# A two-layer graph network on one core: entity tiles of 125 with the shift rows inside them, and edge flags written as fp8 by VectorE

**Trace summary.** How to read it: one execution, slowest core, us unless ns; L and a number is a source line. 1 busy time by engine, 2 the same in 40 slices (tenths; PEclk the granted TensorE clock), 3 DMA queues, 4 the chain that set the end, 5 groups by cost and what they waited for, 6 DMA issues and landing times.

```text
span 1688.3 us, 29882 instructions
## 1 busy us (share of the span) xinstructions
PE 1532.3 (91%) x12636; PEld 577.2 (34%) x12775; DVE 929.9 (55%) x1543; ACT 1168.0 (69%) x1107; POOL 334.5 (20%) x543
## 2 busy tenths in 40 slices
PE   2039999999999999999999999999999999989995
PEld 1012222222222222222222222222222229989995
DVE  7576556675766577567555765766574004223223
ACT  1019898989889898989898989898898980000000
POOL 2522222231223122222222231223120000000000
PEclk7569999999999999999999999999999999999997
DMA  6799898897979797979797888889794315968760
GB/s 176 141 221 212 164 193 162 151 168 157 177 150 189 154 187 151 195 147 188 149 201 147 167 157 163 170 150 190 146 174 122 119 50 182 358 227 276 233 229 19
DMA packets 117015, 291.69 MB, mean 173 GB/s; under 512 B 11088, under 2 KB 11152, under 8 KB 116624
## 3 DMA queue, kind: packets, MB, share of 16 engines
q0 software_dynamic: 73728, 201.36, 63.4%
q1 hardware_dynamic: 40368, 84.07, 14.3%
q10 hardware_dynamic: 2784, 4.29, 0.7%
HBM read 350.34 MB, written 73.47 MB: 251 GB/s over the span
## 4 chain that ended last, share of the span: by engine, by line
PE 69%; issue 20%; DMA 3%; ACT 3%; POOL 2%; ACTq 1%; DVE 1%; POOLq 0%; SPq 0%; DVEq 0%
PE ps L857 29%; PE ps L860 16%; PE ps L829 14%; PE ps L835 9%; DMA edges<-edge 2%; ACTq L704 1%; ACT prob L675 1%; ACT ps L665 1%; POOL off L343 1%; POOL off L348 1%; PE ps L807 1%; PE ps L819 1%; ACT accT L691 1%; DMA rows<-partT 0%; PE ps L890 0%
## 5 line engine op out<-in xcount | busy, mean ns | idle before, releaser
L675 ACT ACTIVATE prob<-ps,t_lo 128x1024 f32<-128x1024 f32 x512 | 568.5, 1110 | 88.6 <-PE ps L835 88.1
L665 ACT ACTIVATE ps<-s_bc,t_hi 128x1024 f32<-128x1024 f32 x512 | 572.7, 1119 | 52.7 <-issue 24.1
L857 PE MATMUL ps<-prob,ent 128*64 128x512 f32 x2048 | 553.2, 618 | 3.4
L860 PE MATMUL ps<-prob,ones 128*32 128x256 f32 x4096 | 327.5, 391 | 0.0
L358 POOL DMA_DIRECT2D edges<-edge x256 | 141.4, 552 | 915.1 <-DVE edge L447 915.1
L452 DVE TENSOR_TENSOR best<-best,off 128x2048 bf16<-128x2048 bf16 x256 | 311.1, 1215 | 0.0
L829 PE MATMUL ps<-off,negbig 128*128 128x512 bf16 x886 | 279.3, 384 | 25.8 <-issue 24.0
L442 DVE TENSOR_SCALAR off<-adjb,code 128x1024 bf16<-128x1024 bf16 x512 | 248.2, 525 | 60.6 <-PE ps L835 57.5
L921 PE MATMUL ps<-adjb,off 128*128 128x129 f16 x4096 | 240.6, 222 | 11.2 <-issue 11.2
L921 PEld LDWEIGHTS ps<-adjb,off 128*128 128x128 fp8e4 x4096 | 238.9, 99 | 11.9 <-issue 11.8
L860 PEld LDWEIGHTS ps<-prob,ones 128*32 128x32 f32 x4096 | 80.6, 108 | 416.3 <-issue 416.3
(11 more groups left out here) (113 smaller groups left out, 409.4 us busy)
## 6 DMA issues: line engine op xcount, KB each, us to landing
adjb<-adj_t POOLq DMA_DIRECT2D x256, 512.0 KB, 12.0
edges<-edge POOLq DMA_DIRECT2D x256, 256.0 KB, 10.0
off<-edges SPq DMA_DIRECT2D x64, 1024.0 KB, 7.0
s_bc<-s_row SPq DMA_DIRECT2D x8, 512.0 KB, 7.9
x_d<-x SPq DMA_DIRECT2D x8, 260.0 KB, 6.9
adjb<-x_d SPq DMA_DIRECT2D x8, 260.0 KB, 4.9
off<-ent_t SPq DMA_DIRECT2D x1, 2048.0 KB, 7.8
off<-x_t SPq DMA_DIRECT2D x1, 2048.0 KB, 12.1
```

The lines of the kernel that those rows point to most:

```text
L665: A.activation(score[t % 2], s_bc[:, bass.ds((b % 2) * IB, IB)], ACT.Relu, scale=REST, bias=t_hi[:, bass.ds(jt, 1)]).then_inc(relu_in, 1)
L675: A.activation(prob[:, t % 2, :], score[t % 2], ACT.Exp, bias=t_lo[:, bass.ds(jt, 1)]).then_inc(prob_in, 1)
L857: M(ps[h * F:(h + 1) * F, 4, :], ent[:, jt, :], prob[:, t % 2, h * HALF:(h + 1) * HALF], start=fresh and t == 0, stop=True, skip_group_che ...
L860: ins = M(ps[r * GROUP:(r + 1) * GROUP, 5, 0:QUART], ones[:, 0:GROUP], prob[:, t % 2, r * QUART:(r + 1) * QUART], start=fresh and t == 0, ...
```

**Timings so far.**

| what | value |
|---|---|
| time, median of 3 (lowest to highest) | 1688.34 us (1688.12 to 1688.43) |
| the profiled execution | 1690.13 us, its span 1688.3 us |
| TensorE busy | 1532.3 us (91%) |
| ScalarE busy | 1168.0 us (69%) |
| VectorE busy | 929.9 us (55%) |
| GpSimd busy | 334.5 us (20%) |
| adjacency load (int32 to bf16) | 256 issues, 12.0 us to landing |
| edge store (bf16 to fp8) | 256 issues, 10.0 us to landing |

**Task.**

```python
# layer 0: 8192 items, 8192 entities, 64 features, adj is 8192 x 8192 int32 (0 or 1, 0.2% ones)
scores = (x @ W @ a1)[:, None] + (ent @ W @ a2)[None, :]
e = where(scores > 0, scores, 0.2 * scores)
e = where(adj > 0, e, -9e15)
h = softmax(e, axis=1) @ ent + x
x = layernorm(x + elu(h))
# layer 1
a = (adj == 1)
x1 = a @ x / a.sum(1)
x = layernorm(x + concat([x1, x]) @ weight + bias)
```

**Modification.** The entities are laid out as 66 tiles of 125 partitions in place of 64 of 128. The three rows that this frees at the bottom of each `off` tile hold the shift's three parts, and the weights of the mask matmul, `negrow`, have ones in those three rows, so that one pair of matmuls adds mask and shift together; a DMA broadcasts the rows into the tiles of a unit before it is used. There are 528 tiles and 264 pairs. `off` becomes a ring of 24 pairs, `prob` has four buffers, the units of the first block have 5, 7, 9 and 12 pairs and all others 17 or 16. The item scores come from a matmul with a transposed x instead of a product and a tree of additions on GpSimd. `edge` is fp8, VectorE writes it so, and its store is a copy of 16-bit words. Layer 1 has 4224 matmuls in groups of 6 tiles. `by_vector` is False everywhere.

```diff
+J = 125
+JT = 66
+RING = 24
+ESLOTS = 4
+PROBS = 4
+UNITS = [(0, k0, k1) for k0, k1 in ((0, 5), (5, 12), (12, 21), (21, BP))]
+UNITS += [(b, k0, k1) for b in range(1, BLOCKS) for k0, k1 in ((0, 17), (17, BP))]
-        edge = sb("edge", [P, PAIRS, PW], BF16)
+        edge = sb("edge", [P, ESLOTS, PW], FP8)
...
+            def place_rows(u):
+                sp.wait_ge(partT_in, u + 1)
+                if u:
+                    sp.wait_ge(rows_ld, rows_due(u - 1))
+                sp.dma_start(rowst[J:P, :].rearrange("k (t p) -> k t p", p=P), partT[:, :]).then_inc(rowst_ld, 16)
+                sp.wait_ge(rowst_ld, 16 * (u + 1))
+                for q, n in slot_runs(u):
+                    sp.dma_start(off[J:P, slot(q):slot(q) + n * PW].rearrange("k (t i) -> k t i", i=IB),
+                                 rowst[J:P, :].unsqueeze(1).to_broadcast([3, n * PAIR, IB])).then_inc(rows_ld, 16)
...
-                pool.dma_start(edges[q].bitcast(FP8), edge[:, q % PAIRS, :]).then_inc(edge_st[q % PAIRS], 16)
+                pool.dma_start(edges[q], edge[0:J, q % ESLOTS, :].bitcast(I16)).then_inc(edge_st[q % ESLOTS], 16)
...
-                    V.tensor_scalar(edge[:, k, :], adjb[:, q % SLOTS, :], 1.0, None, ALU.is_equal).then_inc(pair_done, 1)
+                V.tensor_scalar(edge[0:J, q % ESLOTS, :], a, 1.0, None, ALU.is_equal,
+                                saturate=False).then_inc(edge_in, 1)
...
-                A.activation(score[t % 2], s_bc[:, bass.ds((b % 2) * IB, IB)], ACT.Relu, scale=REST,
-                             bias=t_hi[:, bass.ds(jt, 1)]).then_inc(relu_in, 1)
+                A.activation(score[g % 2][0:J], s_bc[0:J, b % 2, :], ACT.Relu,
+                             bias=t_hi[0:J, jt:jt + 1]).then_inc(relu_in, 1)
...
                 for h in range(2):
-                    M(score[t % 2][:, h * HALF:(h + 1) * HALF], negbig[:, :],
-                      off[:, bass.ds((o % RING) * (OCT * IB) + t * IB + h * HALF, HALF)],
-                      start=False, stop=True, skip_group_check=True)
-                for h in range(2):
-
-                    g = h * GROUP
-                    ins = M(score[t % 2][:, h * HALF:(h + 1) * HALF], onesr[g:g + 3, :],
-                            rows[g:g + 3, c, :], start=False, stop=True,
-                            skip_group_check=True)
-                ins.then_inc(score_in, 1)
+                    ins = M(score[g % 2][:, h * HALF:(h + 1) * HALF], negrow[:, :],
+                            off[:, at + h * HALF:at + (h + 1) * HALF], start=False, stop=True, skip_group_check=True)
+                ins.then_inc(score_in, 1)
...
+                    if u + 1 < U and t == n - (4 if early else 10):
+                        turn_best(u + 1)
+                    if u + 1 < U and t == n - (2 if early else 7):
+                        turn_parts(u + 1)
+                    if t + 1 == n and u + 1 < U:
+                        pe.wait_ge(rows_ld, rows_due(u + 1))
+                    if g + 1 < G:
+                        add(g + 1)
```

More of the change, by code:

```diff
@@ L45 @@
 IT = IB // P
+TILES = N // P
+J = 125
+JT = 66
+JLAST = N - (JT - 1) * J
 PAIR = 2
[L47 to L53, removed]
-SLOTS = 6
-PAIRS_ALL = OCTS * PAIRS
-NONE2 = 0x3F803F80
-PW = PAIR * IB
+PW = PAIR * IB
+BP = JT // PAIR
+TOTAL = BLOCKS * BP
+RING = 24
+SLOTS = 6
+ESLOTS = 4
+LEAD = 21
+PROBS = 4
+GROUP = 3
+GROUPS = BP // GROUP
 FE = F + 1
@@ L60 @@
 XU = 2 * F + 1
+HALF = 512
+HT = HALF // P
+QUART = IB // 4
+COL = 32
 BIG = float(2 ** 30)
@@ L65, with first_pair, pairs_of, opens @@
 CODE0 = 130.0
+NONE2 = 0x3F803F80
 LO = 2048.0
 EPS = 1e-5
[L68 to L78, removed]
+VEC_EVERY = 6
+UNITS = [(0, k0, k1) for k0, k1 in ((0, 5), (5, 12), (12, 21), (21, BP))]
+UNITS += [(b, k0, k1) for b in range(1, BLOCKS) for k0, k1 in ((0, 17), (17, BP))]
+U = len(UNITS)
+def first_pair(u):
+    return UNITS[u][0] * BP + UNITS[u][1]
+def pairs_of(u):
+    return UNITS[u][2] - UNITS[u][1]
+def opens(u):
+    return UNITS[u][1] == 0
+def closes(u):
+    return UNITS[u][2] == BP
+def by_vector(g):
+    return False
+def vector_relus(g):
+    return sum(by_vector(n) for n in range(g + 1))
+def scalar_relus(g):
+    return g + 1 - vector_relus(g)
+def tiles_ready(b):
+    return JT if b == BLOCKS - 1 else (b + 1) * IB // J
+def gnn_program(nc, x_t, xT, adj_t, ent_t, w_t, a_col, wt1, bias1, out):
+    s_row = nc.dram_tensor("s_row", (1, N), F32, kind="Internal").ap()
+    edges = nc.dram_tensor("edges", (TOTAL, J, PW // 2), I16, kind="Internal").ap()
+    x16_d = nc.dram_tensor("x16_d", (N, XW), F16, kind="Internal").ap()
     x1_d = nc.dram_tensor("x1_d", (BLOCKS, P, IT * F), F32, kind="Internal").ap()
@@ L289, in _ @@
+            load_x(0)
+            sp.wait_ge(sline_in, BLOCKS)
+            sp.dma_start(s_row, s_line).then_inc(srow_out, 16)
+            for u in range(U):
+                place_rows(u)
+                b = UNITS[u][0]
+                if opens(u) and b >= 2:
                     store_x1(b - 2)
                     load_x(b - 1)
-                if b + 1 < BLOCKS:
-                    sp.wait_ge(oct_done, b * OPB)
+                if opens(u) and b and b + 1 < BLOCKS:
+                    if b == 1:
+                        sp.wait_ge(srow_out, 16)
+                    sp.wait_ge(sums_in, last_tile(u - 1))
@@ L302, in _ @@
[L302 to L308, removed]
+                    store_x1(b)
                 sp.wait_ge(x16_st, 16 * (b + 1))
[L310 removed]
+                t0, t1 = tiles_ready(b - 1) if b else 0, min(tiles_ready(b), JT - 1)
@@ L390, in _ @@
             V.memset(a_bc[:].rearrange("p a b -> p (a b)"), 1.0).then_inc(prep, 1)
-            V.memset(onesr[:], 1.0).then_inc(prep, 1)
             V.memset(ones[:], 1.0).then_inc(prep, 1)
+            V.memset(negrow[:], 1.0).then_inc(prep, 1)
+            V.memset(small[:, 0:2], -3.0e38).then_inc(prep, 1)
+            dve.wait_ge(ld_w, 32)
+            dve.wait_ge(prep, 4)
+            at[0] = 4
+            for k in range(2):
+                link(V.tensor_scalar(a_bc[:, k, :], a_bc[:, k, :], a_s[:, k:k + 1], None, ALU.mult), prep)
+            dve.wait_ge(pool_c, 3)
+            V.tensor_copy(ident16[:], ident[:]).then_inc(prep, 1)
+            link(V.memset(negrow[:, J:P], 0.0), prep, 1)
+            link(V.tensor_scalar(negrow[0:J, 0:J], ident[0:J, 0:J], -BIG, None, ALU.mult), prep, 1)
             V.memset(x16[:, :, 2 * F:2 * F + 1], 1.0).then_inc(prep, 1)
@@ new lines, in vector_relu, with relus_behind @@
+            def vector_relu(g):
+                b, jt = divmod(g, JT)
+                if b >= 2:
+                    dve.wait_ge(sbc_ld, 16 * (b - 1))
+                dve.wait_ge(prob_in, g - 1)
+                V.tensor_scalar(score[g % 2][0:J], s_bc[0:J, b % 2, :], t_hi[0:J, jt:jt + 1], 0.0,
+                                ALU.add, ALU.max).then_inc(vrelu_in, 1)
+            def relus_behind(q):
+                for g in range((q - LEAD) * PAIR, (q - LEAD + 1) * PAIR):
+                    if by_vector(g):
+                        vector_relu(g)
@@ new lines, in _, with stats, step @@
+            STATS = 8
+            def stats(u):
+                at[0] = 0
+                b = UNITS[u][0]
+                def step(ins):
+                    link(ins, stat_step, u * STATS)
+                dve.wait_ge(best_up, first_pair(u) + pairs_of(u))
+                V.tensor_tensor(best16[0:J, :], best[0:J, 0:IB], best[0:J, IB:PW], ALU.min).then_inc(best_in, 1)
+                if closes(u) and b + 1 < BLOCKS:
+                    dve.wait_ge(best_in, u + 1)
+                    clear_best(b + 1)
+                if u == 0:
+                    dve.wait_ge(scol_ps, 1)
+                    V.tensor_copy(s_col[:], ps[:, 7, HALF - TILES:HALF]).then_inc(mean_step, 1)
+                    V.tensor_reduce(mean_e[:], ps[:, 7, 0:HALF - TILES].rearrange("p (t f) -> p f t", f=F),
+                                    AX.X, ALU.add).then_inc(mean_step, 1)
+                    dve.wait_ge(mean_step, 2)
+                    V.tensor_scalar(mean_e[:], mean_e[:], 1.0 / N, None, ALU.mult).then_inc(mean_step, 1)
+                dve.wait_ge(best_T, u + 1)
+                step(V.tensor_reduce(top[:, :], turn_b[:, :, 0:J], AX.X, ALU.min))
+                step(V.tensor_scalar(stat[:, 1, :], top[:, :].bitcast(I16), small[:, 7:8], small[:, 9:10],
+                                     ALU.mult, ALU.add))
+                s_b = s_col[:, b * IT:(b + 1) * IT]
+                step(V.tensor_tensor(stat[:, 2, :], stat[:, 1, :], s_b, ALU.add))
+                step(V.scalar_tensor_tensor(maxes[:, u % 2, :], stat[:, 2, :], SLOPE, stat[:, 2, :],
+                                            ALU.mult, ALU.max))
+                step(V.scalar_tensor_tensor(stat[:, 3, :], s_b, SLOPE, maxes[:, u % 2, :],
+                                            ALU.mult, ALU.subtract))
+                step(V.tensor_copy(parts[:, 0, :], stat[:, 3, :]))
```

(202 more changed lines are left out.)

526 lines of the change are left out of this document (183 added, 343 removed).

**Estimate beforehand.** The prediction took ScalarE, in place of TensorE, to bound layer 0: 1688 - 47 (tiles) - 43 (start) + 35 (small first units) + 10 (later borders) + 8 (layer 1), about 1652 us, 1612 to 1700 in 8 of 10 cases.

**After the run.** Run time went up by 21.0%.

The changed kernel takes 2042.52 us (median of four, 2039.12 to 2055.56) against 1688.38 us before: 1.210 times as long, 95% interval 1.206 to 1.215. The profiled execution, from which all rows of the changed kernel are read, was the longest of the four: 2055.56 us, its span is 2053.7 us.

A forecast was written before the change was run, and what follows sets the result against it.

The forecast's parts named there:

- layer 1: Last stage, after layer 0: 3% more matmuls, about 8 us more.
- layer 0: Tile stage: 528 tiles of 2.32 us, 1225 us, 47 less than before; 35 and 10 us given back at unit borders.
- the start: Before the first tile: 5 pairs swept and not 16, so tiles from about 75 us, 43 earlier.
- sweeps, statistics and transfers of the small first units: First units of layer 0: each waits for sweeps, statistics and two row transfers; 35 us given back.
- all later borders: Borders of layer 0's later units: 10 us given back.
- the weaker way to end slower: Row transfers queued behind the adjacency's hold up every unit; no size, no own chance (0.19 for slower in all).
- The likeliest case: Whole kernel: 1652 us, with 0.78 for faster; 35 us back at small first units, 10 at later borders.
- ScalarE becomes the bound of layer 0: Layer 0's tiles: TensorE falls to about 2.0 us; ScalarE's Relu and Exp, 1.119 and 1.110 us, bound; 2.32 with gaps.
- the fp8 write: VectorE's flag write, 0.685 us a pair: about 0.53 more at half rate, still covered by a pair's 4.64 us.
- The strongest rival: Flag write at quarter rate, 1.6 us more; VectorE over 5.2 us a pair, kernel near 1770; 0.19 for slower in all.
- the store without a cast: Edge store: moves half the bytes out of SBUF and helps the queues, but does not set the end.

**Why the prediction was wrong.**

The forecast was 1652 us, faster; measured were 2042.5 us, 354 more than before. What failed is that it priced the engines from their rows and gave the new DMAs next to nothing. Its three stages against the profiled execution: layer 1 is 226 us over the forecast, layer 0 is 135 over (1270 forecast, 1405 measured), and the start is 40 over.

- **The main cause: layer 1's edge load.** The forecast took layer 1 to grow with its matmuls, by 8 us. It grew from 299 to 533 us. The load of 125 partitions keeps about 5 of 16 DMA engines busy (a share of 0.34, where loads of 128 partitions had 0.64 and no wait), TensorE waited 161 us for it, and its granted clock was 0.83 and not 0.94. With the same bytes loaded in two DMAs of 112 and 13 partitions the wait was 0.9 us and the kernel took 1837.7 us: 205 of the 354 us lost.
- **The second cause: the rows' two transfers at each border.** Before each of the 18 units the shift's three rows pass through two DMAs. The forecast allowed 35 us for sweeps, statistics and transfers of the small first units and 10 us for all later borders. TensorE waited 215.6 us for the rows, once before the first tile and at all 17 borders. In mid-kernel the two transfers take 20 to 24 us, and they start with only six tiles of 2.19 us, 13 us, left in the unit (two tiles in the first block). With the row transfers and the shift left out (and the edge load in two DMAs) the kernel took 1619.0 us, 219 less than with them; with the chain begun three tiles earlier, 86 less. Row transfers that hold up every unit had been named as the weaker way to end slower, without a time. The likeliest case should have had it: the kernel before already shows loads that land in 5 to 12 us, and two transfers in series were to fit into 13.
- **Confirmed: ScalarE becomes the bound of layer 0.** The forecast put 2.32 us on a tile, for Relu, Exp and small gaps; between borders it is 2.18, without a gap. 528 tiles at 2.18 are 1151 us, 74 less than the 1225 forecast. Without the row transfers ScalarE was busy 393 of 400 us and the kernel was 69 us faster than the one before. So the gain that was forecast for layer 0 is there, and more; the waits for the rows outweighed it.
- **Wrong by 40 us: the start.** Tiles began at 115 us and not at 75. The forecast counted the sweeps that fell away and not the new path to the item scores: the load of the transposed x takes 37.7 us, its fp32 matmuls 27.6 us, the sums over the entities 8.8 and 128 matmuls of one column 23.3 us, all in series in the chain. By the packets in the trace about 20 of the 37.7 us are the fault of layer 1 over again, a load of 125 partitions ahead of it; no run changed it.
- **Right in size: the fp8 write.** The forecast had it at 0.53 us more for a pair of tiles; it is 1.223 us against 0.685, 0.54 more. The strongest rival, a write four times slower and VectorE as the bound, did not come: without the row transfers VectorE was busy 336 of 400 us and kept up. The forecast held that the store without a cast would not set the end, and in this kernel it is worth 42 us: with bf16 flags and the casting store put back the kernel took 2084.3 us, because the row transfers, which are on the path, run beside that store (waits of 253 and not 216 us).

The Trainium skill, page DVE: opcode table, instruction layouts, handler registers and perf-mode slots, section 7, has a one-source operation with an fp8 stream reach two elements a cycle at most, where 2-byte ones on both sides can reach four. The 1.223 and 0.684 us of this case agree.

Why the rows take so long has two parts. The first transfer, of 6 KB, takes 1.9 us where the DMA engines are nearly idle (a share of 0.06) and 6.3 to 8.0 us in mid-kernel, where the adjacency's traffic fills them. The second, a broadcast into three partitions, takes 11.4 us for 192 KB even at the last border, with no adjacency load beside it, and 11.8 us when it is spread over more engines; there the engines' share rose from 0.27 to 0.82 and the time did not fall. So spreading it brought the waits from 215.6 to 192.6 us only. Whether the source's or the target's partitions set that limit was not tested.

**What to carry to other kernels.**

When a change alters the partition count of a tile, look at every DMA that moves it: 125 in place of 128 cost the engines 3% more tiles, and 205 us in one plain load. The sign here was a DMA that is waited for at a share near a third, which is 5 engines of 16. A value that must travel through two DMAs before its first use needs a lead longer than both latencies as they are under load: 20 to 24 us here, which is up to 11 tiles of 2.19 us (an estimate from the two), where the kernel leaves six. A broadcast into a few partitions is priced by its bytes and not by the number of DMA engines. A store that waits for nothing can still be worth tens of us (42 here), through the transfers beside it.

**What the runs showed of the hardware that was not expected.**

- A DMA of 125 partitions issued from SyncE moved 124 GB/s in all at a DMA share of 0.34; in two DMAs of 112 and 13 partitions the stretch had 200 GB/s at 0.86. The adjacency's loads of 125 partitions, issued from GpSimd, showed no such loss.
- A DMA of 6 KB took 1.9 to 2.1 us at a DMA share of 0.01 to 0.06, and 6.3 to 8.0 us in mid-kernel at a share of 0.95 to 1.03.
- A broadcast of 192 KB into three partitions, with nothing of the adjacency beside it, took 11.42 us in one DMA (share 0.27) and 11.79 us, from the last issue on, in three DMAs over more engines (share 0.82, 33 GB/s).
- 128 matmuls of one fp32 column each, over 64 rows, took 23.25 us, 0.18 us each, their weight loads included.
